# Landmark attention: 36 moving columns in place of 9 in the sums over the values, 72 in place of 8 in the last product of the inverse

### What does this kernel compute?

```python
def iterative_inv(mat, n_iter=6):
    I = jnp.eye(m)
    K = mat
    denom = jnp.max(jnp.sum(K, axis=-2), axis=-1)
    V = swapaxes(K, -1, -2) / denom
    for _ in range(n_iter):
        KV = K @ V
        V = 0.25 * V @ (13 * I - KV @ (15 * I - KV @ (7 * I - KV)))
    return V
...
Q_l = Q.reshape(b, H, M, n // M, HD).mean(axis=-2)
K_l = K.reshape(b, H, M, n // M, HD).mean(axis=-2)
kernel1 = softmax(einsum('bhnd,bhmd->bhnm', Q, K_l))
kernel2 = softmax(einsum('bhmd,bhkd->bhmk', Q_l, K_l))
kernel3 = softmax(einsum('bhmd,bhnd->bhmn', Q_l, K))
SV = (kernel1 @ iterative_inv(kernel2)) @ (kernel3 @ V)
```

### What does the change do?

The step `w` takes for each head not that head's 9 columns but those of four heads in a row, so `v_and_one` gets three more heads at its end (zeros for the values, ones for the added column, written once at the start). The products go to areas of 36 columns per pair; the readers take the first 9 of each as before. The last product of the inverse takes all 72 columns of its right operand; its reader still takes the last 8 (the other 64 columns of the combination were not computed for this product and hold those of an earlier one).

```diff
--- before.py
+++ after.py
@@ -1403,7 +1403,7 @@
 
     w, name, tiles, PAIRS, MARKS, ROUNDS = core.w, "L1a", ATT_TILES, HEADS // 2, 64, 6
     EACH = SEQ // MARKS
-    QUADS, WIDE = 4, MARKS + HD
+    QUADS, WIDE, HEADS4 = 4, MARKS + HD, 4 * (HD + 1)
     W = lambda k: w[f"{name}_{k}"]
     INV = 1 + 2 * ROUNDS
     STEPS = [(("inv", 0, 0), 0), (("inv", 1, 0), 0), (("S1",), 0), (("max1",), 0), (("q",), 1), (("k",), 1),
@@ -1444,7 +1444,7 @@
         sums = sb("sums", [128, 2, MARKS])
 
         qlm, klm = sb("ql_by_head", [128, QUADS, MARKS]), sb("kl_by_head", [128, 2, QUADS, MARKS])
-        vx = sb("v_and_one", [128, tiles, HEADS, HD + 1])
+        vx = sb("v_and_one", [128, tiles, HEADS + 3, HD + 1])
         P3T, P1T = sb("exp3T", [128, tiles, HEADS * MARKS]), sb("exp1T", [128, PAIRS, SEQ])
         P2, KW = sb("exp2", [128, PAIRS, MARKS]), sb("K_and_w", [128, PAIRS, WIDE])
         max2, sum2, inv2 = sb("max2", [128, PAIRS]), sb("sum2", [128, PAIRS]), sb("inv_sum2", [128, PAIRS])
@@ -1509,13 +1509,11 @@
                         wait(pe, f_done[g], ROUNDS * n + r + 1)
                     else:
                         wait(pe, x_done[g], ROUNDS * n + r + 1)
-                    last = j == INV - 1
                     for q in range(4):
                         p = 4 * g + q
                         for c in range(2):
                             left, right = (KW, KW) if j == 0 else (S, F) if second else (X, X)
-                            cols = slice(MARKS, WIDE) if last else slice(0, WIDE)
-                            ins = pe.matmul(gx[g][half(c), q, cols], left[half(c), p, 0:MARKS], right[half(c), p, cols],
+                            ins = pe.matmul(gx[g][half(c), q, :], left[half(c), p, 0:MARKS], right[half(c), p, :],
                                             start=True, stop=True)
                     ins.then_inc(full[g], 1)
 
@@ -1585,13 +1583,13 @@
                             wait(pe, exp3_done, 2 * n + step[1] + 1)
                             if step[1] == 0:
                                 wait(pe, *BR.emptying([("v",)], n))
-                            to = out[:, 0:PAIRS * 16].rearrange("p (k f) -> p k f", k=PAIRS)
+                            to = out[:, 0:PAIRS * HEADS4].rearrange("p (k f) -> p k f", k=PAIRS)
                             for p in range(4 * step[1], 4 * step[1] + 4):
                                 for t in range(tiles):
                                     for c in range(2):
                                         h = 2 * p + c
-                                        ins = pe.matmul(to[half(c), p, 0:HD + 1], P3T[:, t, h * MARKS:h * MARKS + MARKS],
-                                                        vx[:, t, h, :], start=t == 0, stop=t == tiles - 1,
+                                        ins = pe.matmul(to[half(c), p, :], P3T[:, t, h * MARKS:h * MARKS + MARKS],
+                                                        vx[:, t, h:h + 4, :], start=t == 0, stop=t == tiles - 1,
                                                         tile_position=(0, 64 * c))
                             if step[1] == 0:
                                 continue
@@ -1696,7 +1694,7 @@
                         elif kind == "v":
                             if n:
                                 wait(eng, *BR.filling(("w", 0), n - 1))
-                            copy(vx[:, :, :, 0:HD], src[:, 0:SEQ].rearrange("p (t h d) -> p t h d", t=tiles, d=HD))\
+                            copy(vx[:, :, 0:HEADS, 0:HD], src[:, 0:SEQ].rearrange("p (t h d) -> p t h d", t=tiles, d=HD))\
                                 .then_inc(BR.by["act"], 1)
                         elif kind == "outT":
                             if n:
@@ -1834,7 +1832,7 @@
                             if n:
                                 for g in range(2):
                                     wait(dve, full[g], INV * (n - 1) + 1)
-                            src = of(("w", 0), n)[:, 0:PAIRS * 16].rearrange("p (k f) -> p k f", k=PAIRS)
+                            src = of(("w", 0), n)[:, 0:PAIRS * HEADS4].rearrange("p (k f) -> p k f", k=PAIRS)
                             dve.reciprocal(inv3[:, :], src[:, :, HD]).then_inc(inv3_done, 1)
                             dve.wait_ge(inv3_done, n + 1)
                             dve.tensor_tensor(KW[:, :, MARKS:WIDE], src[:, :, 0:HD], over(inv3[:, :], HD), ALU.mult)\
@@ -1933,6 +1931,7 @@
                 pool.sem_inc(norms.yn_free, 2)
                 norms.rstd_carried(pool, 2)
                 pool.memset(nm3[:, :, :], 0.0)
+                pool.memset(vx[:, :, HEADS:HEADS + 3, 0:HD], 0.0)
                 pool.memset(nm1[:, :, :, :], 0.0)
                 pool.memset(z6x[:, :, :], 0.0).then_inc(cleared, 1)
                 pool.wait_ge(cleared, 1)
```

### What does the profiler show before the change?

One profiled execution on the slowest core, in us unless ns is written; L12 is line 12 of the kernel. 1 busy time (PEld: TensorE's weight loads), 2 busy tenths in 40 slices (PEclk: granted clock), 3 DMA queues, 4 the chain that ended last, 5 costly groups with the idle time before them and its releaser, 6 DMA issues. The chain is left out here.

```text
span 2357.3 us, 47802 instructions
## 1 busy us (share of the span) xinstructions
PE 2156.6 (91%) x18404; PEld 1296.6 (55%) x18404; DVE 1390.3 (59%) x3738; ACT 1094.1 (46%) x1779; POOL 705.0 (30%) x1410
## 2 busy tenths in 40 slices
PE   6787999999997999997799969999969999899998
PEld 4533777777775444443566644444436666444443
DVE  6964566666665555544688856777648888212111
ACT  3432445555554444442477753333316777433332
POOL 2233233333332001001667730010135775201000
PEclk9997899999999999999799989999978999999999
DMA  2001000000000000001433310000024333000000
GB/s 63 1 8 51 3 3 3 3 3 3 3 3 15 1 1 1 0 0 50 113 97 110 101 35 0 1 1 1 1 83 111 95 108 94 2 5 9 5 9 9
DMA packets 55765, 70.94 MB, mean 30 GB/s; under 512 B 8258, under 2 KB 43394, under 8 KB 55010
## 3 DMA queue, kind: packets, MB, share of 16 engines
q1 hardware_dynamic: 54708, 66.68, 9.9%
q0 software_dynamic: 832, 1.21, 0.3%
HBM read 52.88 MB, written 14.68 MB: 29 GB/s over the span
## 5 line engine op out<-in xcount | busy, mean ns | idle before, releaser
L1294 DVE TENSOR_REDUCE L3a_neg_max<-L3a_R 128x4 f32<-128x1024 f32 x128 | 154.6, 1219 | 31.9 <-PE L3a_R L1098 31.2
L1294 DVE TENSOR_REDUCE L2a_neg_max<-L2a_R 128x4 f32<-128x1024 f32 x128 | 154.6, 1219 | 31.9 <-PE L2a_R L1098 31.2
L379 PE MATMUL L1f_Y<-L1f_hidden,ffn_weights 128*128 128x512 f32 x320 | 162.2, 596 | 1.1 <-ACT L1f_cwT L599 1.1
L445 ACT ACTIVATE L2f_activated<-L2f_G,zero 128x512 f32<-128x512 f32 (+1 forms) x104 | 71.4, 687 | 188.0 <-PE L2f_C L370 172.4
L503 DVE TENSOR_TENSOR L1f_hidden<-L1f_C,L1f_activated 128x512 f32<-128x512 f32 x128 | 88.4, 691 | 117.9 <-ACT L1f_activated L445 116.9
L1185 ACT ACTIVATE L2a_expT<-L2a_R,zero 128x1024 f32<-128x1024 f32 x128 | 139.9, 1111 | 37.2 <-PE L2a_R L1110 37.1
L1185 ACT ACTIVATE L3a_expT<-L3a_R,zero 128x1024 f32<-128x1024 f32 x128 | 139.9, 1111 | 34.0 <-PE L3a_R L1110 33.9
L445 ACT ACTIVATE L1f_activated<-L1f_G,ffn_weights 128x512 f32<-128x512 f32 x128 | 87.9, 687 | 143.8 <-PE L1f_C L370 143.4
L495 DVE SCALAR_TENSOR_TENSOR L3f_hidden<-L3f_U,ffn_weights,L3f_activated 128x512 f32<-128x512 f32 x32 | 23.8, 746 | 214.5 <-ACT L3f_activated L445 214.3
L363 PE MATMUL L1f_G<-L1f_xnT,ffn_weights 128*128 128x512 f32 x280 | 143.1, 596 | 0.0
L1518 PE MATMUL L1a_G<-L1a_3R_R_and_4z_u,L1a_R_and_u 64*64 64x72 f32 (+1 forms) x3072 | 121.2, 222 | 19.2 <-DVE L1a_3R_R_and_4z_u L1763 18.8
(11 more groups left out here) (482 smaller groups left out, 4892.3 us busy)
## 6 DMA issues: line engine op xcount, KB each, us to landing
L2a_q_stack<-L2a_scratch SPq DMA_DIRECT2D x32, 288.0 KB
L2a_k_stack<-L2a_scratch SPq DMA_DIRECT2D x96, 96.0 KB
L3a_q_stack<-L3a_scratch SPq DMA_DIRECT2D x32, 288.0 KB
L3a_k_stack<-L3a_scratch SPq DMA_DIRECT2D x96, 96.0 KB
L2a_scratch<-L2a_parts SPq DMA_DIRECT2D x32, 192.0 KB, 3.5
L3a_scratch<-L3a_parts SPq DMA_DIRECT2D x32, 192.0 KB, 3.5
ffn_weights<-in_L1f_w SPq DMA_DIRECT2D x2, 1024.0 KB, 6.7
ffn_weights<-in_L3f_h SPq DMA_DIRECT2D x2, 1024.0 KB, 8.1
```

The source lines that it names most:

```text
L379: ins = pe.matmul(Y[:, :], w, hid[0:items[k].rows, items[k].buffer, :], start=j == 0, stop=j == len(down) - 1 and not more)
L445: eng.activation(out, gate_bank(s, k)[0:it.rows, :], it.func, bias=core.zero[0:it.rows, :] if it.bias is None else it.bias, scale=1.0 if i ...
L1294: dve.tensor_reduce(nmax[:, n % 2, c // 4, c % 2, at:at + 4], src, AX.X, ALU.max, negate=True)\
```

### What were the times without the change?

| what | value |
|---|---|
| median of 3 runs | 2389.48 us (2390.96, 2359.31, 2389.48) |
| the profiled execution | 2359.36 us, span 2357.3 us |
| mean granted TensorE clock, whole span | 0.956 |
| busy share: PE, PEld, DVE, ACT, POOL | 91%, 55%, 59%, 46%, 30% |
| one batch of L1a, from one start of the first product to the next (431.58 to 464.49 us) | 32.91 us |
| stretches of 8 us between 244 and 748 us with a granted clock under 0.98 | from 268 (0.79), 300 (0.86), 308 (0.93), 428, 524, 620 and 684 us (0.79 each) |
| largest waits of TensorE for the products of the inverse | 48.2 us for the combination of VectorE (L1763), 3.9 us for the result by head (L1772) |

### What was expected?

TensorE was taken to bound the landmark stage. Falls gone, 9 us, less added cost, 3 us, made 6 us against the profiled execution; with possibly more falls in slower runs, 12 us off the median gave 2377 us, range 2343 to 2391 us.

### Faster or slower?

Faster: a run takes 0.75% less time than it did.

| | median | range | runs |
|---|---|---|---|
| before | 2361.32 us | 2356.16 to 2392.19 us | 20 |
| after | 2351.85 us | 2342.19 to 2353.61 us | 20 |

The ratio is 0.9925, 95% interval 0.9896 to 0.9954; that of the two medians alone is 0.9960. How large the gain comes out depends on how the longer and the shorter executions of before are weighed, and the medians hide half of it: the executions of the kernel before form two groups, 11 of 20 between 2356 and 2362 us and 9 between 2388 and 2393 us, and the kernel after has one group only, whose slowest execution (2353.61 us) is faster than the fastest of before (2356.16 us). The profiled execution after took 2352.59 us.

A forecast was written before the change was run, and what follows sets the result against it.

The forecast's parts named there:

- mechanism: Landmark stage: clock halves at six batch seams behind 8- and 9-column matmuls; more columns there should end most falls.
- base: Whole kernel: the median of the runs before, spread from 2359 to 2391 us, from which 12 us were taken.
- The cost per fall: Seams between batches: first product 1.78 in place of 1.22 us, scores 2.09 in place of 1.15 us; 1.5 us per fall.
- Six falls: Landmark stage: half-level clock at six batch seams, 9 us for six, most of them expected to go.
- the rows that I read: Profile rows at a seam: first product of the next batch 1.78 us, scores behind it 2.09 us.
- The added cost: Wider matmuls: last product 1.8 us, sums 0 to 3.6 us, likely about 1 us; 3 us in the net.
- every nanosecond added to a matmul lies on the path: Landmark stage: TensorE busy 7.74 us of 8 us with short waits, so added matmul time counts in full.
- a compromise of 12 us: Whole kernel: 12 us taken off the median, as slower runs may hold more falls; net against the profiled execution 6 us.
- 24 us for 16 falls: Slower runs before: falls at all 16 seams of the landmark stage would lose 24 us.

### Why was the prediction right in its mechanism and wrong in its base?

**What was forecast.** I forecast 2377 us for the changed kernel (measured 2351.85 us), by taking 12 us off a median of 2389.48 us of three runs before. Of the mechanism I said that TensorE's clock falls to its lower level at the seam between two batches (from the last product of one inverse to the first of the next), behind matmuls of 8 and 9 columns, and that more columns there would take most of the falls away, while the wider matmuls cost about 3 us.

**The main cause, shown.** The change takes away every fall of TensorE's clock at the seams between the batches of the landmark stage (the attention L1a). In that stage the mean granted clock goes from 0.98 (an execution of 2359 us) or 0.90 (one of 2391 us) to 1.00, where 1.00 is 2.4 GHz and the lower level is half of it. The 15 batches from the first product of the first batch to that of the last took 480.6 us or 510.3 us before and 472.0 us after. The executions of before fell into two groups, near 2360 us and near 2391 us, and the kernel after has one, at 2342 to 2354 us; its median is 8 us under that of the shorter group (2359.95 us) and 40 us under that of the longer (2391.49 us).

**It is the columns, not the time and not the wait.** With the last product of the inverse alone widened from 8 to 72 columns, the kernel took 2349.77 us and had no fall, though its batches were as far apart as undisturbed ones of the kernel before (31.34 us); so neither a longer batch nor a shifted seam did it. With the sums alone widened from 9 to 36 columns it took 2350.30 us and had no fall either, and there TensorE's wait at the seam was as long as before (0.26 to 0.27 us); so it was not a shorter wait. With one 8-column matmul made twice and nothing widened, seven falls stayed in the profiled execution and the kernel took 2362.09 us. Either half of the change is enough by itself; together they give no more.

**What was right.** The cost per fall was read rightly: the first product lost 0.56 us and the scores 0.94 us, which I gave as 1.5 us, and the batches with a fall measure 1.57 us longer. Six falls were in the trace, and I put 9 us on them; they gave 9.4 us. Only three of the six sit just as in the rows that I read (the first product at 1.78 or 1.79 us); in the others the first product takes 2.19, 1.22 and 1.23 us and the steps behind it the rest, and the batch is 32.87 to 32.95 us all the same.

**The added cost was too high.** I had 1.8 us for the last product and about 1 us for the sums, 3 us in all. Measured: 0.05 us per batch, 0.8 us in all. The last product's 0.11 us per batch vanish in a wait of 0.26 us for VectorE's result by head that stood behind it anyway. I had said that every nanosecond added to a matmul lies on the path because TensorE is busy for 7.74 of 8 us; but this wait stands right behind the widened instructions and became shorter by as much as they became longer. Only the sums cost, at 1.06 us in place of 1.04 us for each 32 instructions.

**The step that failed: the base.** The forecast was 2389.48 us, the median of three runs, less 12 us. But the kernel before has two levels, 31 us apart, and the median of three runs only told which of the two came up twice; over 20 runs it is 2361.32 us. I saw the spread, ascribed it to more falls, and then took a compromise of 12 us off the higher level. My own mechanism, followed through, gives two sums and no compromise: from the profiled execution of 2359 us the falls seen, 9 us, less the cost of 3 us, which makes 2353 us and is close to the measured time; from 2391 us all that the longer executions lose. The second I priced at 24 us for 16 falls of the short kind (there are 15 seams). The falls of the longer executions are longer ones: first product, scores and query projection all run at half clock, 2.79 us per seam, in 14 of the 15 batches, 39 us (14 x 2.79) in place of the 9.4 us of the shorter execution. So the change is worth about 8 us against one group and 40 us against the other, and 2377 us is a time that fits neither: it lies above the 2361.32 us that the kernel before has as its median, so that it reads as a slowing where the kernel became faster. That the range, 2343 to 2391 us, holds the measured time is owed to its width, which reaches from under the lower level of before up to the upper one.

**Waiting does not explain the falls.** The Trainium skill's page "TensorE: Matmul & The Clock Gate", section "HAM oscillation — how this bites in real kernels", tells of a clock that swings because TensorE waits too long between groups of matmuls. In this case's trace the falls come with TensorE waiting at most 0.26 us at the seam and busy for 7.74 of the 8 us; gaps do not explain them, and with the sums alone widened the wait stayed and the falls ended. The section "What's actually happening" of the same page of the Trainium skill says that how many matmuls of one kernel run at the lower clock at first differs from run to run, by the phase of the chip's activity monitor when the kernel starts. Here the same program took 2359 and 2391 us, with six short falls or a longer one at every seam; no run shows whether the start decides between them.

**What stays open.** Why a longer fall leads to the next is not shown: the batches of the longer executions settle at 34.13 us and stay there, which suggests that fall and seam then keep the same distance, but no run set that distance on purpose. The run with one matmul made twice had falls and yet none of its ten executions near 2391 us, so the longer group can go without a wider matmul. Nor was it tried how few columns would do, or whether the added columns must hold values that are not zero; here they hold other heads' values and, in the last product, an older result.

### What carries over to other kernels?

When TensorE is busy throughout and its matmuls still take twice as long in places, look at the granted clock by short stretches and at how few columns the instructions ahead of each fall move: wider operands can cost almost nothing and keep the clock up (here 0.8 us paid in the stage, and 9.4 us or about 39 us of falls gone). Look at every single time of the kernel before, not the median: two groups are two forecasts, and a profile of each group shows what a change can take from it. Time added right ahead of a wait for another engine may come out of that wait, as 0.11 us came out of 0.26 us here; the distance between the starts of the steps on either side of it shows whether it did.

### What did the runs show of the hardware that was not expected?

- TensorE's granted clock fell to the lower of its levels while the engine was busy for 97% of the time (7.74 of 8 us); close ahead of the falls stood 96 instructions of 8 and 9 columns, with 16 of 72 columns among them.
- The falls can come in step with the program: in both profiled executions near 2391 us they came at every seam, with 34.12 to 34.15 us per batch over the last ten batches; in both near 2359 us only six seams had one. Of the 52 executions of the kernel before on record, 29 were of the longer group.
- The instructions of 64 rows by 72 columns started 36 ns apart and those of 8 or 9 columns 32.5 ns; 36 columns cost 33 ns (1.06 us per 32), so a ninth of the columns saved a tenth of the time.
